# Rotary step by exchanged partition blocks, value products in groups of six, and a self-attention product with stationary values, in a four-block attention kernel on one core

## Chip, cores and metric

The kernel runs on one core of one Trainium2 chip. The metric is the device time of one execution in microseconds (us); less is better. The program works through 32 batches one after another in a software pipeline, so that one execution holds the whole computation.

## What is computed

Four blocks follow one another for each of 32 batches. `x` is 100 x 128 per batch, `ctx` is 1444 x 128, everything is float32.

```python
# L0: RMS norm, 16 heads of 64, rotary position, 64-wide segments, 16 persistent keys and a pooled memory key; then a gated feed-forward
ang = jnp.repeat(pos[:, None].astype(jnp.float32) * inv[None, :], 2, axis=-1)
def rope(t):
    z = t.reshape(t.shape[:-1] + (-1, 2))
    rh = jnp.stack([-z[..., 1], z[..., 0]], axis=-1).reshape(t.shape)
    return t * cos + rh * sin
# L1: cross-attention of x on ctx (1444 keys, 16 heads of 8), residual, layer norm
# L2: attention(ln32(x), ln32(x), ...): self-attention over the 100 rows, 16 heads of 8
#     attention(ln32(x), context, ...): cross-attention on ctx, 16 heads of 8; then a gated feed-forward
# L3: softmax(x @ ctx.T) @ ctx, added to x
x = _L0_xattn_ref(x, ctx_1024, ...)
x = _L1_xattn_ref(x, ctx_1024, ctx_1024, ...)
x = _L2_xattn_ref(x, ctx_1024, ...)
x = _L3_xattn_ref(x, ctx_1024)
```

The rotary step pairs neighbouring components 2i and 2i+1 of each head. Since queries and keys are both turned and only their product is used, any one order of the 64 components serves, if queries, keys and persistent keys share it.

## The kernel before

**Pipeline.** The work of a batch is cut into streams (`local` is L0, `prep1`/`stacks1`/`maxima1`/`cross1`/`pv1` belong to L1 and to L2's self-attention, `keys2`/`queries2`/`values2`/`maxima2`/`cross2`/`pv2` to L2's cross-attention, `final` to L2's end and L3). `LAGS` says how many batches a stream lags behind `local`, so one iteration holds L0 of one batch beside L1, L2 and L3 of up to four earlier ones. There are 4 iterations that fill the pipeline (`fill0` to `fill3`), 28 of the loop (7 rounds of 4, with a barrier of all engines after each round), and 4 that drain it.

**Order.** Each engine runs its queue in order. For each engine and stream, `PLACES` holds a table of numbers: ticks of the stream and the place at which each stands. `merged` sorts the steps of all streams of an engine by place and issues them in that order. So the table decides what stands behind what on TensorE (PE), ScalarE (ACT), VectorE (DVE), GpSimd (POOL) and SyncE's DMA queue (SP). Data dependences are semaphore waits that the steps issue themselves.

**The two large cross-attentions.** 96 units per iteration (48 of each cross-attention, `USTEPS`), each of four heads by 128 keys. `scores` (L1687) writes a unit into one of two halves of the PSUM tile `unit`; ScalarE's `exp` (L2022) takes it to one of `PROBS` = 9 buffers `prob`; `values` (L1704) multiplies four heads at once in four column tiles of 32, into `pv_acc`. `weighted` issues them in groups of `PV_UNITS` = 4 units, so 24 groups per iteration. A third user of PE is `rowmax` (L1647, 78 per iteration), whose bank VectorE reads for row maxima (L2217).

**Rotary step.** For each of 8 pairs of heads, PE computes four products of the normalised rows (100 and one pooled row, 101 columns) into one bank of `bank_l` (L1746): queries and keys from `w_qkv`, and both again from `w_rot`, a copy of the weights with neighbouring columns swapped. VectorE multiplies the first half by cosines (L2320) and the second by signed sines (L2321); GpSimd adds them into `qT0` (in the tile `wide0`) and `kbd0` (L2507, L2512).

**Self-attention of L2** (in `cross1`). Scores (L1845), maximum and difference (VectorE), exp (ScalarE), then PE transposes the unnormalised probabilities (L1852), ScalarE moves them to `probT`, and PE takes 16 products with the probabilities stationary and 8 columns of values moving (L1859):

```python
last = mm(bank("os")[0:T, h * DH:(h + 1) * DH], probT[0:T, h, :], vs[:, h * DH:(h + 1) * DH], start=True, stop=True)
```

VectorE multiplies by the reciprocal sums (L2405), PE transposes, ScalarE moves (`osT`), and one product with `wo1` (L1610) gives `outs`, from which VectorE makes `x4`. The next iteration's `queries2` begins with `x4`.

## Time and profile before

| | |
|---|---|
| time before, median of 3 runs | 3829.46 us (3827.8 to 3835.3) |
| the profiled execution, its own time | 3833.17 us |
| its span, first to last instruction | 3831.4 us |
| mean granted TensorE clock | 0.979 of full speed |
| PE busy | 3590.9 us |
| DVE busy | 3069.5 us |
| ACT busy | 2346.2 us |
| POOL busy | 1307.4 us |

"Busy" is the time in which at least one instruction of the engine was under way. A row of the timeline gives the start, the duration, the engine, the line, what was written from what, and how many instructions were merged; the start of the next row on the same engine tells how long the engine was kept. A float32 product shows as two records (two LDWEIGHTS and two MATMUL), a bfloat16 product as one.

### The profile page before, as it was taken

Reading aid. Unit: us, or ns where it says so; the run is one execution under the profiler, and the core shown is the slowest. Engines: PE = TensorE matmul, PEld = TensorE weight load, DVE = VectorE, ACT = ScalarE, POOL = GpSimd, SP = SyncE. Lnnn points to the kernel's source line nnn. Section 1 sums busy time; section 2 is a strip of 40 time slices with the busy share of each in tenths; the row PEclk is TensorE's granted clock in tenths of the full one; section 3 lists DMA queues with packets and bytes.
Section 4 is the critical chain, followed back from the end, with each engine's and each line's share of the span. In section 5 each row is a group of like instructions: output and inputs, shape, how many; then the busy total and the mean of one; then the engine's idle time right before and its main releaser. Section 6 shows DMA issues by size and latency. Waiting matters only on the chain. (4 is left out here: it accounts for less than half of the span.)

```text
span 3831.4 us, 118093 instructions
## 1 busy us (share of the span) xinstructions
PE 3590.9 (94%) x45824; PEld 2591.2 (68%) x45824; DVE 3069.5 (80%) x7110; ACT 2346.2 (61%) x5089; POOL 1307.4 (34%) x1898
## 2 busy tenths in 40 slices
PE   4799999999999999999999999999999999999987
PEld 3566777667676667767766677776777666776654
DVE  2687888888888888888888888887888878888763
ACT  1356666666666666666666666666666666666653
POOL 2532443332333333333333244333234333333210
PEclk9999999999999999999999999999999999999997
DMA  2243343454433444434444434344343444444422
GB/s 89 63 102 101 88 104 99 112 122 96 113 90 96 116 112 103 115 87 95 110 112 122 96 101 99 92 124 112 94 122 89 95 110 112 114 104 110 107 67 47
DMA packets 229262, 387.16 MB, mean 101 GB/s; under 512 B 120310, under 2 KB 129384, under 8 KB 228444
## 3 DMA queue, kind: packets, MB, share of 16 engines
q1 hardware_dynamic: 228700, 379.48, 39.9%
q8 instruction: 375, 6.14, 0.7%
q14 instruction: 187, 1.53, 0.2%
HBM read 301.58 MB, written 77.53 MB: 99 GB/s over the span
## 5 line engine op out<-in xcount | busy, mean ns | idle before, releaser
L2022 ACT ACTIVATE prob<-unit 128x400 f32<-128x400 f32 x3072 | 1422.1, 502 | 547.3 <-PE unit L1687 510.9
L2217 DVE TENSOR_REDUCE mx<-rowmax 128x1 f32<-128x481 f32 (+3 forms) x2496 | 1537.6, 649 | 159.7 <-PE rowmax L1647 153.6
L1687 PE MATMUL unit<-q_stack,k_stack 128*128 128x200 bf16 x6144 | 914.3, 254 | 82.7 <-ACT prob L2022 43.2
L1647 PE MATMUL rowmax<-khi,q_rows 128*128 128x481 bf16 (+3 forms) x2496 | 816.2, 373 | 35.3 <-DVE q_rows L2210 19.5
L1687 PEld LDWEIGHTS unit<-q_stack,k_stack 128*128 128x128 bf16 x6144 | 517.6, 99 | 443.7 <-ACT prob L2022 191.4
L1704 PE MATMUL pv_acc<-prob,v_aug 128*9 128x100 f32 x24576 | 669.8, 252 | 2.0 <-ACT v_aug L1993 1.1
L1704 PEld LDWEIGHTS pv_acc<-prob,v_aug 128*9 128x9 f32 x24576 | 497.0, 91 | 166.7 <-issue 115.9
L1647 PEld LDWEIGHTS rowmax<-khi,q_rows 128*128 128x128 bf16 (+1 forms) x2496 | 235.8, 102 | 239.9 <-DVE mx L2217 112.2
L2482 POOL TENSOR_TENSOR kf<-kf,khi 128x481 f32<-128x481 f32 (+1 forms) x192 | 211.8, 1103 | 339.5 <-ACT kf L1980 335.0
L2507 POOL TENSOR_TENSOR wide<-rope_a,rope_b 128x100 f32<-128x100 f32 x256 | 101.5, 397 | 589.4 <-DVE rope_b L2321 586.7
L2524 POOL TENSOR_TENSOR sm<-sm,stat_local 100x468 f32<-100x468 f32 x128 | 123.7, 966 | 285.6 <-DVE stat_local L2338 285.3
L2486 POOL TENSOR_TENSOR klo<-kf,kmid 128x481 bf16<-128x481 f32 (+1 forms) x192 | 211.4, 1101 | 15.4
L2512 POOL TENSOR_TENSOR kbd<-rope_a,rope_b 64x101 f32<-64x101 f32 x512 | 202.7, 396 | 40.1
L1746 PEld LDWEIGHTS bank_l<-xnT,w_qkv 128*128 128x128 f32 x1024 | 150.0, 196 | 37.5 <-DVE rope_b L2321 14.3
L1991 ACT ACTIVATE v_aug<-bank_s 128x512 f32<-128x512 f32 (+1 forms) x192 | 107.9, 562 | 99.0 <-PE bank_s L1623 96.9
L1746 PE MATMUL bank_l<-xnT,w_qkv 128*128 128x101 f32 x1024 | 158.5, 278 | 6.4 <-DVE rope_b L2321 6.0
L1746 PE MATMUL bank_l<-xnT,w_rot 128*128 128x101 f32 x1024 | 160.2, 280 | 0.0
L2465 POOL TENSOR_TENSOR stat_queries<-stat_queries,minus_half 100x1 f32<-100x1 f32 x32 | 17.9, 559 | 369.9 <-DVE stat_queries L2154 369.9
L1746 PEld LDWEIGHTS bank_l<-xnT,w_rot 128*128 128x128 f32 x1024 | 138.9, 197 | 0.0
L1957 ACT ACTIVATE sm<-bank_s 100x481 f32<-100x481 f32 (+1 forms) x96 | 54.9, 572 | 126.7 <-PE bank_s L1929 126.7
L1760 PE MATMUL bank_l<-kbd,wide 128*100 128x234 f32 x512 | 126.2, 370 | 5.2 <-DVE sm L2335 4.1
L2518 POOL TENSOR_TENSOR sm<-sm,stat_local 100x468 f32<-100x468 f32 x128 | 123.8, 977 | 14.3 <-DVE stat_local L2326 14.2
(198 smaller groups left out, 5909.4 us busy)
## 6 DMA issues: line engine op xcount, KB each, us to landing
k_stack<-k_parts SPq DMA_DIRECT2D x1536, 90.2 KB, 3.7
ctxT<-in_ctxT SPq DMA_DIRECT2D x160, 722.0 KB, 4.7
k_parts<-khi SPq DMA_DIRECT2D x64, 361.0 KB, 3.3
k_parts<-kmid SPq DMA_DIRECT2D x64, 361.0 KB, 3.8
k_parts<-klo SPq DMA_DIRECT2D x64, 361.0 KB, 3.9
ctxN<-in_ctx_main SPq DMA_DIRECT2D x32, 704.0 KB
q_stack<-q_parts SPq DMA_DIRECT2D x768, 12.5 KB
q_stack<-mrow SPq DMA_DIRECT2D x128, 0.8 KB
```

The lines of the kernel that those rows point to most:

```text
L1647: mm(rowmax[0:w, (n + L) % 2, 0:cw], flat[:, t * P:t * P + w], kpart[L, "hi"][:, at:at + cw], start=True, stop=True).then_inc(*up(f"max{L} ...
L1687: last = mm(unit[:, u % 2, i * 2 * T:(i + 1) * 2 * T], k_stack[:, p, at:at + P], qs[:, 2 * p * T:2 * (p + 1) * T], start=True, stop=True)
L1704: last = mm(pv_acc[32 * j:32 * j + VW, g * T:(g + 1) * T], v_aug[L][:, c, VW * h:VW * (h + 1)], prob[ring(L, u)][:, j * T:(j + 1) * T], st ...
L1746: last = mm(bank("qk", p)[:, n * W:(n + 1) * W], w[:, at + p * P:at + (p + 1) * P], xnT[:], start=True, stop=True)
L1760: last = mm(bank("score0", g)[0:T, i * 2 * KEYS0:(i + 1) * 2 * KEYS0], qT0[:, p, :], kbd0[:, p].rearrange("p j k -> p (j k)"), start=True, ...
L2022: nc.scalar.activation(prob[ring(L, u)][:], unit[:, u % 2, 0:GROUP * T], ACT.Exp, scale=scale).then_inc(*up(f"prob{L}", 1))
L2217: v.tensor_reduce(mx[L][0:w, t, s:s + 1], rowmax[0:w, (n + L) % 2, 0:K_CUTS[s][1]], AX.X, ALU.max).then_inc(*up(f"max{L}_read", 1))
L2482: g.tensor_tensor(f, f, hi, ALU.subtract).then_inc(*up(f"k{L}_r", 1))
L2486: g.tensor_tensor(lo, f, mid_, ALU.subtract).then_inc(*up(f"k{L}_lo", 1))
L2512: g.tensor_tensor(kbd0[q, p, j, 0:W], ra[q, W:2 * W], rb[q, W:2 * W], ALU.add).then_inc(*up("roped", 1))
L2518: g.tensor_tensor(d, d, by_head(sta[0:T, 32 + 4 * n:36 + 4 * n]), ALU.mult).then_inc(*up("prob0", 1))
L2524: g.tensor_tensor(d, d, by_head(sta[0:T, 16 + 4 * n:20 + 4 * n]), ALU.subtract).then_inc(*up("shifted0", 1))
```

## The change

It makes three edits, and the tables of places are new throughout.

1. **Rotary step.** The columns of the query and key weights are put in another order on the host: within a head, the 32 even components first, then the 32 odd ones. `w_rot` is gone. PE computes two products per pair of heads instead of four, and one bank holds two pairs, so there are 4 steps instead of 8. ScalarE copies the bank in four pieces of 32 partitions, each piece to the neighbouring block of 32 (0 and 1 exchanged, 2 and 3 exchanged), into `rope_b`. VectorE then multiplies the bank by cosines and `rope_b` in place by sines, for two pairs at once. GpSimd's additions stay.
2. **Value products in sixes.** `PV_UNITS` is 6 and `PROBS` is 12, so there are 16 groups per iteration.
3. **Self-attention.** GpSimd multiplies the probabilities by the reciprocal sums before they are transposed (VectorE now makes sums and reciprocals group by group). PE takes 16 products with 8 columns of values stationary and 100 columns moving, four heads in four column tiles. ScalarE copies the result in four pieces of 8 partitions into `pv`, and four products with `wo1`, spread to the same partitions on the host, accumulate `outs`. The transpose `osT` and VectorE's multiplication are gone.

Beside these, `y` and `x6` share a buffer, so the wait for the store of the batch before stands ahead of the writing of `x6`.

```diff
-        ("probTs", 4, "act", "cross1"), ("os", 1, "dve", "cross1"), ("osT", 1, "act", "cross1"), ("outs", 1, "dve", "cross1")],
+        ("probTs", 4, "act", "cross1"), ("os", 1, "act", "cross1"), ("outs", 1, "dve", "cross1")],
...
-PROBS = 9
-PV_UNITS = 4
+PROBS = 12
+PV_UNITS = 6
...
-                [5, 6, 10, 12, 14, 16, 18, 20, 22, 24, 26, 28, 30, 32, 34, 36, 38, 40, 42, 44, 46, 48, 50, 57, 62,
-                 64, 66, 71],
+                [5, 6, 10, 12, 16, 20, 24, 28, 30, 32, 34, 36, 38, 40, 42, 44, 46, 48, 50, 57, 62, 64, 66, 71],
+                [4.187, 9.266, 11.03, 11.959, 16.75, 21.54, 26.33, 31.121, 33.397, 35.673, 37.467, 39.26, 41.388,
...
-        w_rot = sb("w_rot", [P, 2 * E0])
-        wo1 = sb("wo1", [P, D])
+        wo1 = sb("wo1", [P, 4, D])
-        rope_a = sb("rope_a", [P, 2, 2 * (T + 1)])
-        rope_b = sb("rope_b", [P, 2, 2 * (T + 1)])
+        rope_a = sb("rope_a", [P, 2, 2, 2 * (T + 1)])
+        rope_b = sb("rope_b", [P, 2, 2, 2 * (T + 1)])
-        y = sb("y", [T, D])
+        y = x6
...
-                    for p in range(PAIRS):
-                        yield 12 + 2 * p
-                        if p == 0:
+                    for n in range(PAIRS // 2):
+                        yield 12 + 4 * n
+                        if n == 0:
                             pe.wait_ge(*nth("xn_out", 1))
                             pe.wait_ge(*nth("mem_out", 1))
-                        bank_free(pe, "qk", p)
-                        for n, (w, at) in enumerate(((w_qkv, 0), (w_qkv, E0), (w_rot, 0), (w_rot, E0))):
-                            last = mm(bank("qk", p)[:, n * W:(n + 1) * W], w[:, at + p * P:at + (p + 1) * P], xnT[:],
-                                      start=True, stop=True)
+                        bank_free(pe, "qk", n)
+                        for i in range(2):
+                            for j, at in enumerate((0, E0)):
+                                p = 2 * n + i
+                                last = mm(bank("qk", n)[:, (2 * i + j) * W:(2 * i + j + 1) * W],
+                                          w_qkv[:, at + p * P:at + (p + 1) * P], xnT[:], start=True, stop=True)
                         last.then_inc(*up("qk", 1))
...
-                        pe.wait_ge(*nth("exps", g + 1))
+                        pe.wait_ge(*nth("probs", g + 1))
...
-                        last = mm(bank("os")[0:T, h * DH:(h + 1) * DH], probT[0:T, h, :], vs[:, h * DH:(h + 1) * DH], start=True, stop=True)
+                        g, j = h // 4, h % 4
+                        last = mm(bank("os")[32 * j:32 * j + DH, g * T:(g + 1) * T], vs[:, h * DH:(h + 1) * DH], probT[0:T, h, :],
+                                  start=True, stop=True)
                     last.then_inc(*up("os", 1))
-                    yield 86
-                    transpose("osT", on["cross1"][:], D, T, *nth("os_out", 1))
                     yield 88
-                    project("outs", oT["cross1"][:], wo1[:], T, D, *nth("osT_out", 1))
+                    pe.wait_ge(*nth("os_out", 1))
+                    bank_free(pe, "outs")
+                    for g in range(4):
+                        last = mm(bank("outs")[0:T, 0:D], pv[:, g * T:(g + 1) * T], wo1[:, g, :], start=(g == 0), stop=(g == 3))
+                    last.then_inc(*up("outs", 1))
...
-                    was(act, "cross1", "pv1T", 1)
+                    was(act, "cross1", "outs", 1)
...
+                    W = T + 1
+                    for n in range(PAIRS // 2):
+                        yield 13 + 4 * n
+                        act.wait_ge(*nth("qk", n + 1))
+                        if n >= 2:
+                            act.wait_ge(*nth("roped", 6 * (n - 1)))
+                        for q in range(4):
+                            into, out_of = slice(32 * q, 32 * q + 32), slice(32 * (q ^ 1), 32 * (q ^ 1) + 32)
+                            last = nc.scalar.activation(rope_b[into, n % 2], bank("qk", n)[out_of, 0:4 * W].rearrange(
+                                "p (i w) -> p i w", i=2), ACT.Copy)
+                        last.then_inc(*up("swapped", 1))
...
-                    move("osT", 0, oT["cross1"][:], bank("osT")[:, 0:T])
+                    act.wait_ge(*nth("os", 1))
+                    for j in range(4):
+                        q = slice(32 * j, 32 * j + DH)
+                        last = nc.scalar.activation(pv[q, :], bank("os")[q, 0:4 * T], ACT.Copy)
+                    last.then_inc(*up("os_out", 1))
...
-                    for p in range(PAIRS):
-                        yield 13 + 2 * p
-                        dve.wait_ge(*nth("qk", p + 1))
-                        if p >= 2:
-                            dve.wait_ge(*nth("roped", 3 * (p - 1)))
-                        v.tensor_tensor(rope_a[:, p % 2, :], bank("qk", p)[:, 0:2 * W], cos2[:], ALU.mult)
-                        v.tensor_tensor(rope_b[:, p % 2, :], bank("qk", p)[:, 2 * W:4 * W], sin2[:], ALU.mult).then_inc(*up("qk_out", 1))
+                    both = lambda t: t.unsqueeze(1).to_broadcast([P, 2, 2 * W])
+                    for n in range(PAIRS // 2):
+                        yield 14 + 4 * n
+                        dve.wait_ge(*nth("swapped", n + 1))
+                        v.tensor_tensor(rope_a[:, n % 2], bank("qk", n)[:, 0:4 * W].rearrange("p (i w) -> p i w", i=2),
+                                        both(cos2[:]), ALU.mult).then_inc(*up("qk_out", 1))
+                        v.tensor_tensor(rope_b[:, n % 2], rope_b[:, n % 2], both(sin2[:]), ALU.mult).then_inc(*up("turned", 1))
...
+                    def own_sums(g):
+                        dve.wait_ge(*nth("exps", g + 1))
+                        r = stat["cross1"][0:T, 32 + 4 * g:36 + 4 * g]
+                        link(v.tensor_reduce(r, sm[:, 4 * g:4 * g + 4, 0:T], AX.X, ALU.add))
+                        v.reciprocal(r, r).then_inc(*up("rsums", 1))
...
+                        if g:
+                            yield 72.3 + 1.8 * g
+                            own_sums(g - 1)
...
-                    sums("cross1", T, "s")
-                    yield 85
-                    dve.wait_ge(*nth("rsums", 1))
-                    dve.wait_ge(*nth("os", 1))
-                    v.tensor_tensor(on["cross1"][:].rearrange("p (h d) -> p h d", d=DH), bank("os")[0:T, 0:D].rearrange("p (h d) -> p h d", d=DH),
-                                    wide(stat["cross1"][0:T, 32:48], DH), ALU.mult).then_inc(*up("os_out", 1))
+                    own_sums(3)
...
+                    left(dve, "stored")
...
-                        yield 14 + 2 * p
-                        pool_eng.wait_ge(*nth("qk_out", p + 1))
+                        yield 15 + 2 * p
+                        pool_eng.wait_ge(*nth("qk_out", p // 2 + 1))
...
+                        pool_eng.wait_ge(*nth("turned", p // 2 + 1))
...
+                        pool_eng.wait_ge(*nth("rsums", g + 1))
+                        d = sm[:, 4 * g:4 * g + 4, 0:T]
+                        g_ = stat["cross1"][0:T, 32 + 4 * g:36 + 4 * g]
+                        nc.gpsimd.tensor_tensor(d, d, g_.unsqueeze(2).to_broadcast([T, 4, T]), ALU.mult).then_inc(*up("probs", 1))
...
+    cos, sin = (t.reshape(DH0 // 2, 2, W).swapaxes(0, 1).reshape(DH0, W) for t in (cos, sin))
...
+def _by_quadrant(w):
+
+    out = np.zeros((4, P // 4, 4, D), w.dtype)
+    out[:, :DH] = w.reshape(4, 4, DH, D).transpose(1, 2, 0, 3)
+    return out.reshape(P, 4, D)
...
-    swapped = qkv[:, :2 * E0].reshape(D, E0, 2)[:, :, ::-1].reshape(D, 2 * E0)
+    parted = qkv[:, :2 * E0].reshape(D, 2 * H, DH0 // 2, 2).swapaxes(2, 3).reshape(D, 2 * E0)
...
-        "w_qkv": qkv, "w_rot": swapped,
+        "w_qkv": np.concatenate([parted, qkv[:, 2 * E0:]], axis=1),
```

The table of places moves instructions on every engine. ScalarE's queue, second iteration of a loop round, at the rotary step of `local` (`khi`, `kf`: keys of L1; `prob`: exp of a unit; `sm<-bank_s`: L3's scores). Before:

```order
L2022 ACTIVATE prob<-unit 128x400 x5
L1979 ACTIVATE khi<-bank_s,cols 128x482
L1980 ACTIVATE kf<-bank_s,cols 128x482
L1957 ACTIVATE hT_final<-bank_s 128x100
L2022 ACTIVATE prob<-unit 128x400 x2
L1957 ACTIVATE sm<-bank_s 100x482
L1957 ACTIVATE sm<-bank_s 100x481
L2022 ACTIVATE prob<-unit 128x400 x2
L1957 ACTIVATE sm<-bank_s 100x481
L2022 ACTIVATE prob<-unit 128x400 x3
L1979 ACTIVATE khi<-bank_s,cols 128x481
L1980 ACTIVATE kf<-bank_s,cols 128x481
```

and in the change:

```order
L1973 ACTIVATE khi<-bank_s,cols 128x482
L1974 ACTIVATE kf<-bank_s,cols 128x482
L2032 ACTIVATE rope_b<-bank_l 32x404 x4
L2016 ACTIVATE prob<-unit 128x400 x2
L1973 ACTIVATE khi<-bank_s,cols 128x481
L1974 ACTIVATE kf<-bank_s,cols 128x481
L2016 ACTIVATE prob<-unit 128x400 x2
L2032 ACTIVATE rope_b<-bank_l 32x404 x4
L1951 ACTIVATE hT_final<-bank_s 128x100
L2016 ACTIVATE prob<-unit 128x400 x4
L1951 ACTIVATE sm<-bank_s 100x482
L2032 ACTIVATE rope_b<-bank_l 32x404 x4
```

Three of the four blocks of four copies (L2032) stand here between moves of keys and exps; the fourth follows after two more rows.

PE's queue at the same place (x2 counts products; `bank_l<-xnT` is the rotary step's). Before:

```order
L1911 MATMUL bank_s<-hT_final,wf 128x100 x4
L1687 MATMUL unit<-q_stack,k_stack 128x200 x2
L1746 MATMUL bank_l<-xnT,w_qkv 128x101 x2
L1746 MATMUL bank_l<-xnT,w_rot 128x101 x2
L1647 MATMUL rowmax<-khi,q_rows 128x481
L1647 MATMUL rowmax<-khi,q_rows 128x482
L1687 MATMUL unit<-q_stack,k_stack 128x200 x2
L1704 MATMUL pv_acc<-prob,v_aug 9x100 x16
L1687 MATMUL unit<-q_stack,k_stack 128x200 x4
L1911 MATMUL bank_s<-hT_final,wf 128x100 x4
L1687 MATMUL unit<-q_stack,k_stack 128x200 x4
L1647 MATMUL rowmax<-khi,q_rows 128x481 x2
```

and in the change:

```order
L1635 MATMUL rowmax<-khi,q_rows 128x481
L1635 MATMUL rowmax<-khi,q_rows 128x482
L1736 MATMUL bank_l<-xnT,w_qkv 128x101 x4
L1635 MATMUL rowmax<-khi,q_rows 128x481
L1911 MATMUL bank_s<-wf,hid 100x128 x4
L1675 MATMUL unit<-q_stack,k_stack 128x200 x4
L1635 MATMUL rowmax<-khi,q_rows 128x481
L1635 MATMUL rowmax<-khi,q_rows 128x482
L1604 MATMUL bank_s<-ctxT,w 128x481
L1675 MATMUL unit<-q_stack,k_stack 128x200 x4
L1635 MATMUL rowmax<-khi,q_rows 128x481
L1736 MATMUL bank_l<-xnT,w_qkv 128x101 x4
```

The products with `w_rot` are gone, and a step of four `w_qkv` products stands where two of each stood, half as often.

PE's queue at the end of the iteration, with the self-attention product (L1859 before, L1850 now) and `outs`. Before:

```order
L1852 MATMUL bank_c<-ident,sm 100x100 x4
L1687 MATMUL unit<-q_stack,k_stack 128x200 x2
L1623 MATMUL bank_s<-w,ctxT 128x128 x4
L1687 MATMUL unit<-q_stack,k_stack 128x200 x2
L1859 MATMUL bank_c<-vs,probT 100x8 x16
L1605 MATMUL bank_s<-ident,mxm 3x128
L1704 MATMUL pv_acc<-prob,v_aug 9x100 x16
L1605 MATMUL bank_c<-ident,junk_cross 128x100
L1623 MATMUL bank_s<-w,ctxT 128x128 x4
L1610 MATMUL bank_c<-wo,oT_cross 100x128
L1802 MATMUL bank_l<-w_ff,hid 100x128 x3
```

and in the change:

```order
L1842 MATMUL bank_c<-ident,sm 100x100 x4
L1675 MATMUL unit<-q_stack,k_stack 128x200 x4
L1635 MATMUL rowmax<-khi,q_rows 64x482
L1850 MATMUL bank_c<-probT,vs 8x100 x16
L1635 MATMUL rowmax<-khi,q_rows 64x481
L1692 MATMUL pv_acc<-prob,v_aug 9x100 x24
L1792 MATMUL bank_l<-w_ff,hid 100x128 x3
L1635 MATMUL rowmax<-khi,q_rows 64x481
L1857 MATMUL bank_c<-wo,pv 100x128 x4
L1593 MATMUL bank_s<-ident,mxm 3x128
```

The transpose of `junk_cross` (`osT`) is gone, `outs` is four products (L1857) instead of one, and a group of 24 value products (six units) stands between the self-attention product and `outs`.

## Rows read from the trace of the kernel before

**Rows 1.** The page, part 1: busy time and share of the span

```profile
PE 3590.9 (94%) x45824; PEld 2591.2 (68%) x45824; DVE 3069.5 (80%) x7110; ACT 2346.2 (61%) x5089; POOL 1307.4 (34%) x1898
```

**Rows 2.** Windows: one iteration, then four; busy per engine, granted clock, DMA

```profile
993.10:1105.50 112.40, 109.05 (x1435) 79.42 (x1433) 95.43 (x223) 73.23 (x159) 40.63 (x60) 1.00 0.43 106
...
880.90:1334.80 453.90, 438.56 (x5734) 319.52 (x5733) 382.15 (x890) 293.50 (x637) 162.91 (x237) 0.99 0.43 105
```

**Rows 3.** Waits of PE in 993 to 1105 us: us, times, longest

```profile
PE unit L1687 <- ACT prob L2022: 1.5, 2, 1.2
```

**Rows 4.** Timeline of PE, one pair of heads in the rotary step

```profile
1061.42 0.61 PE L1746 MATMUL bank_l<-xnT,w_rot 128*128 128x101 f32 x4
1061.87 0.34 PE L1687 MATMUL unit<-q_stack,k_stack 128*128 128x200 bf16 x2
```

**Rows 5.** PE: one value group, two groups adjoining, and the page's group

```profile
1062.13 0.87 PE L1704 MATMUL pv_acc<-prob,v_aug 128*9 128x100 f32 x32
1062.94 0.27 PE L1605 MATMUL bank_s<-ident,mxm 128*4 128x128 f32 x1
...
1107.10 1.56 PE L1704 MATMUL pv_acc<-prob,v_aug 128*9 128x100 f32 x64
1108.59 0.52 PE L1687 MATMUL unit<-q_stack,k_stack 128*128 128x200 bf16 x4
...
L1704 PEld LDWEIGHTS pv_acc<-prob,v_aug 128*9 128x9 f32 x24576 | 497.0, 91 | 166.7 <-issue 115.9
```

**Rows 6.** Timeline of PE at the self-attention product, `osT` and `outs`

```profile
1030.34 2.91 PE L1859 MATMUL bank_c<-vs,probT 100*100 100x8 f32 x32
1033.11 0.27 PE L1605 MATMUL bank_s<-ident,mxm 128*3 128x128 f32 x1
...
1034.11 0.30 PE L1605 MATMUL bank_c<-ident,junk_cross 100*128 100x100 f32 x1
1034.25 1.08 PE L1623 MATMUL bank_s<-w,ctxT 128*128 128x128 f32 x8
1035.17 0.38 PE L1610 MATMUL bank_c<-wo,oT_cross 128*100 128x128 f32 x2
1035.39 0.82 PE L1802 MATMUL bank_l<-w_ff,hid 114*100 114x128 f32 x6
```

**Rows 7.** Groups by line: busy us, mean ns, idle before, releasers

```profile
L2022 ACT ACTIVATE prob<-unit 128x400 f32<-128x400 f32 x3072 | 1422.1, 502 | 547.3 <-PE unit L1687 510.9 <-issue 2.0 <-PE pv_acc L1704 1.1
...
L2518 POOL TENSOR_TENSOR sm<-sm,stat_local 100x468 f32<-100x468 f32 x128 | 123.8, 977 | 14.3 <-DVE stat_local L2326 14.2
...
L2321 DVE TENSOR_TENSOR rope_b<-bank_l,sin 128x202 f32<-128x202 f32 x256 | 90.8, 355 | 0.0
...
L2399 DVE TENSOR_TENSOR sm<-bank_c,stat_cross 100x400 f32<-100x400 f32 x128 | 73.5, 574 | 4.4
...
L2007 ACT ACTIVATE pv<-pv_acc 9x400 f32<-9x400 f32 x128 | 63.4, 495 | 37.5 <-PEq L2575 24.9 <-PE pv_acc L1704 3.6 <-issue 2.8
```

**Rows 8.** Windows: the rotary stretch of that iteration

```profile
1056.00:1086.00 30.00, 29.92 (x337) 21.36 (x336) 26.70 (x60) 17.49 (x35) 14.65 (x25) 1.00 0.40 109
```

**Rows 9.** Line L2190: duration ns least/median/most, first and last start

```profile
L2190 DVE TENSOR_TENSOR x<-junk_cross,x_kept x32: 291/1024/1060, 217.4 to 3684.1; 100x128 f32<-100x128 f32 x32
...
L2190 DVE TENSOR_TENSOR x<-junk_final,x_kept x32: 291/292/293, 368.9 to 3792.6; 100x128 f32<-100x128 f32 x32
```

**Rows 10.** Timeline of PE at the head of an iteration

```profile
1037.75 0.74 PE L1687 MATMUL unit<-q_stack,k_stack 128*128 128x200 bf16 x4 [1.20 <-ACT prob L2022]
...
1044.85 0.57 PE L1647 MATMUL rowmax<-khi,q_rows 128*128 128x482 bf16 x2 [0.69 <-DVE q_rows L2210]
```

**Rows 11.** Timeline of PE in the first filling iteration, two pairs

```profile
36.62 1.18 PE L1746 MATMUL bank_l<-xnT,w_qkv 128*128 128x101 f32 x4 [0.74 <-DVE rope_b L2321]
...
39.38 1.18 PE L1746 MATMUL bank_l<-xnT,w_qkv 128*128 128x101 f32 x4 [0.73 <-DVE rope_b L2321]
```

**Rows 12.** Timeline of DVE: the wait for the weights

```profile
24.17 0.26 DVE L1343 COPY v_aug<-cols 128x16 f32<-128x16 f32 x2 [10.61 <-DMA kbd<-in_pm_k]
```

337 lines of the change are left out of this document (155 added, 182 removed), and 815 rows, old and new, of the table PLACES.

## The prediction

> **What bounds the kernel now.** The page's busy shares come first [rows 1]: TensorE (PE) is busy for 94% of the span, VectorE (DVE) for 80%, ScalarE (ACT) for 61%, GpSimd (POOL) for 34%. A share is an average, so the second view is one iteration of the loop between two stores [rows 2]: it lasts 112.4 us, with PE busy for 109.1 at a granted clock of 1.00 (the 2.4 GHz level), DVE for 95.4, ACT for 73.2, POOL for 40.6. Four iterations take 453.9 us, 4.3 more than four times 112.4: the barrier after each round. The waits of PE in that iteration are short, the longest group 1.5 us [rows 3]. So PE is the bound, and what is to be read of it is how long a step keeps it: the distance from a row's start to the next row's start, since the ends of products overlap with what follows.
>
> **TensorE, per iteration of the loop.** (a) Rotary step: the products with `w_rot` of one pair keep PE from 1061.42 to 1061.87 [rows 4], 0.45 us; eight pairs give 3.6 us removed. The `w_qkv` products stay. (b) Value groups: 32 records keep PE for 0.81 us, 64 adjoining records for 1.49 [rows 5], so the second group added 0.68 and a group that stands alone pays 0.13 us on top. The page puts 115.9 us of idle weight loading before such groups down to issue; over 32 x 22 entries (22, since two pairs adjoin) that is 0.16 us each, partly covered by the product before. Per entry saved the price is thus between 0.13 and 0.29; I take 0.17, as most of the second part overlaps. The entries fall from 22 to 16: 1.0 us removed. (c) Self-attention: the 16 products keep PE for 2.77 us [rows 6]. In their new shape they are like the value products (9 columns stationary, 100 moving, four column tiles): 0.68 for 32 records and one entry, 0.9 us; 1.9 removed. `osT` kept PE for 0.14. `outs` kept it for 0.22 and becomes eight records of 128 columns, for which the eight of L1623 took 0.92 [rows 6]; 0.7 added. Together 1.3 removed. The sum is 3.6 + 1.0 + 1.3 = 5.9 us per iteration, if PE stays the bound throughout.
>
> **ScalarE.** Added are 16 copies of 32 partitions x 404 and 4 of 8 x 400, less one small move. The nearest row is the copy of 9 partitions x 400 out of PSUM, 0.495 us each [rows 7], or 0.46 each back to back, as the exps show (1422.1 us over 3072). That is 20 x 0.46 = 9.2 us, so ACT goes to about 82 us of an iteration: not the bound by its sum.
>
> At this place the Trainium skill speaks against the change: "TensorEngine Tiling (Array Packing)", section "PSUM Bottleneck", says that after TensorE is sped up by column tiles the copies out of PSUM may become what limits. By that rule edit (c) alone would gain nothing, as its four copies, about 1.9 us by the trace, are as long as what the tiles save.
>
> **VectorE.** Rotary step: 16 multiplications of 202 columns at 0.355 [rows 7] go, 5.7 us; 8 of 404 columns come, the nearest row 0.574 for 400 columns [rows 7], 4.6 us. The multiplication of `on` goes (a 128-wide operation takes 0.29 [rows 9]), and three more small reciprocals come (between nothing and three times 0.29; I take 0.5). Net 0.9 less: about 94.5 us.
>
> **GpSimd.** Four multiplications of 400 columns, by 0.977 for 468 columns [rows 7] 0.83 each, 3.3 us. POOL has 70 us to spare [rows 2], so the sum costs nothing; the cover is that the transposes wait for `probs` at the end of the iteration, where each group is 0.9 us later after its exp, and value groups and row maxima stand between. If that cover were gone, it would cost PE up to 3.3 us.
>
> **Where not all of it is collected.** In the stretch that holds all eight pairs of heads, 30 us long, PE is busy 29.9, DVE 26.7, ACT 17.5 [rows 8]. The change takes 3.6 from PE and 1.1 from DVE, and gives ACT its 16 copies, 7.4 us. If the stretch shrank by all of 3.6, to 26.4, ACT would be busy 24.9 of it (94%) and DVE 25.6 (97%), in a place where PE waits for both: scores alternate between two halves of `unit`, row maxima between two banks, and a block of four copies holds every exp behind it on ACT for 1.85 us, while PE makes a unit's scores in 0.17. And `rope_b` now goes PE, ACT, DVE, POOL instead of PE, DVE, POOL, with the bank freed only after ACT and DVE. Bounds for what is given back here: nothing (the new order puts enough other products beside each block), and 4 x 1.85 = 7.4 us (PE stands still for every block). I take 1.9, about half a microsecond a block, since 0.17 + 1.2 us of other products (row maxima, a value group, keys) stand beside each block in the new order. So 5.9 - 1.9 = 4.0 us per iteration remain. The head of the iteration, where PE waits for exps and for `q_rows` [rows 10] (1.20 and 0.69 us), keeps its length: `x4`, on which it hangs, comes after shorter products (1.9, and `osT` and the multiplication of `on`, 0.4) but longer copies and `outs` (1.6 + 0.7), which is even. `pv` must be free of `outs` before it takes the next sums of `pv_acc`; `outs` stands ahead of them on PE anyway. The store, now waited for before `x6`, was issued an iteration earlier: nothing.
>
> A second rule speaks against the new multiplication of `rope_b` in place, both of whose inputs lie in SBUF. The trace shows such a case: the same addition takes 0.29 us at one place and 1.02 in the median at another, where POOL works beside it [rows 9]. The Trainium skill, "SBUF — State Buffer", section "Who interferes with whom", gives that rule: a VectorE instruction with two SBUF inputs and a GpSimd instruction that reads SBUF block each other. By the row, 0.73 us for each of four blocks would be 2.9 us of DVE; by the sum without it, 0. I keep half, 1.5 us, inside the 1.9.
>
> **Filling and draining.** In the first filling iteration a pair takes 2.76 us (36.62 to 39.38) [rows 11], all of it chain. Two pairs after the change: eight records (2.0), four copies (1.85), one multiplication (0.57), three handovers (0.4), 4.8 instead of 5.5: 4 x 0.7 = 3 us. The other seven outer iterations hold part of what a loop iteration holds: some 11 us together. The weights arrive before 24.17 us [rows 12]; 1 MB less of them, 0.2 MB more of `wo1`, I put at 2 us (0 to 4). Together 16.
>
> **Sum.** 28 x 4.0 + 16 = 128 us. The profiled execution took 3833.2 us (span 3831.4), 3.7 above the median of 3829.5. From it 3705; from the median 3702, which is the forecast.
>
> **Rivals.**
> (A) *All is collected*: PE stays the only bound and gives back nothing. For it: PE's waits are 1.5 us now [rows 3], and ACT has 39 us free in an iteration. Against it: the 94 and 97% above. 28 x 5.9 + 18 = 183, 3646 us.
> (B) *VectorE takes over*: 94.5 us of work plus its own waits for links and PE (17 us now [rows 2]) leave PE at its mercy; only 2 us per iteration come in. For it: 97% in the rotary stretch, 1.02 us beside POOL [rows 9]. Against it: these 17 us are mostly waits for a late PE, which shrink with it. 28 x 2.0 + 12 = 68, 3761 us.
> (C) *Slower*: the blocks of copies stall PE. Each of the four blocks holds the exps for 1.85 us; if PE stood still for all of it, 7.4 us, and for two of POOL's late `probs`, 1.7, the iteration would be 9.1 - 5.9 = 3.2 us longer: 28 x 3.2 = 90, less 5 for the outer iterations, gives 3914. It decides from 1.5 us of standstill a block on (5.9 / 4). Against it: the order places them one at a time between keys and exps.
> (D) *The change doesn't do what it says*: groups of six save no entry, since PE waits for the sixth exp instead (up to 0.46 us for each of the two added units, 16 groups). Then 1.0 is not gained and up to some 3 lost in places without cover; the result falls between forecast and (B), near 3735 us.
>
> **How the numbers follow.** Forecast 0.55; (A) 0.15; (B) 0.12; (D) 0.13; (C) 0.05. From 3646 of (A) to 3761 of (B): the range leaves the outer half of each out, 3650 to 3760. About 0.2%, 8 us, is what a measurement of this kernel can tell from no change. Faster by more: all but (C) and a tail of (B): 0.94. Within: 0.02. Slower: 0.04, (C) less its mild part.
>
> **What the profile of the changed kernel would show.** An iteration of 108.4 us between stores where it was 112.4 (106.5 by (A), 110.4 by (B)); no row with `w_rot`, 16 value groups per iteration of 48 records that keep PE for 1.15 us each; a self-attention product of 0.9 us and `outs` of 0.9; 512 copies into `rope_b` of 0.45 to 0.55 us; ACT near 82 us, DVE near 94.5; waits of PE for ACT and DVE up by 1 to 3 us per iteration, at the blocks of copies. The prediction is wrong if copies of 32 partitions to another block take far more than 0.5 us, if the granted clock in the loop leaves 1.00, or if PE's waits grow by over 5.9 us.

## The result: 3797.9 us, and the profile after

The changed kernel takes 3797.9 us in the median of four runs (3789.2 to 3799.3), the kernel before 3830.1 in four. The ratio is 0.991, with a 95% interval of 0.9895 to 0.9925. So the change gives 32 us where 128 were forecast, and the time lies outside the range. The profiled span fell from 3831.4 to 3797.5 us, 33.9.

Part 1 of the page after, busy time and share of the span, answers to [rows 1]:

```profile
PE 3450.6 (91%) x44960; PEld 2427.1 (64%) x44960; DVE 3065.5 (81%) x6918; ACT 2608.1 (69%) x5697; POOL 1422.1 (37%) x2026
```

PE's busy time fell by 140.3 us and the span by 33.9, so PE's idle time rose by 106.4. DVE's sum hardly moved (4.0 us less over the whole run, where 0.9 in each iteration was forecast). One ordinary iteration (one without a barrier) after, between two stores as in [rows 2], with busy time per engine, granted clock and DMA share:

```profile
645.56:755.46 109.90, 104.65 (x1407) 74.21 (x1407) 95.53 (x217) 81.23 (x178) 44.22 (x64) 1.00 0.43 108
```

Where in the program the 33.9 us lie is read off the stores, taken at VectorE's row that writes the output of a batch. The first is 1.9 us earlier after the change (424.84 for 426.74), the stretch behind the 28th is 2.8 us shorter, and the 27 iterations between the two take 3032.1 us for 3061.3. Of these, 21 are ordinary: 110.6 us in the mean after, between 108.8 and 114.4, against 112.5 before, 1.9 less each. Six hold a barrier: 118.2 for 116.4, 1.8 *more* each.

Who makes PE wait says the list of waits of PE over the whole span (us in total, times, longest), here its head:

```profile
PE unit L1675 <- PEq L2588: 53.9, 8, 7.8
PE rowmax L1635 <- DVE mx L2219: 42.1, 138, 1.3
PE unit L1675 <- ACT prob L2016: 38.5, 117, 1.4
PE bank_l L1593 <- DVE xs_local L2168: 33.6, 3, 26.1
PE bank_c L1593 <- DVE xs_cross L2170: 29.2, 29, 1.2
PE bank_s L1593 <- DVE qf L2200: 12.9, 13, 2.4
PE rowmax L1635 <- DVE q_rows L2212: 11.3, 28, 1.6
```

The same view of the kernel before:

```profile
PE unit L1687 <- PEq L2575: 24.2, 8, 3.4
PE rowmax L1647 <- DVE mx L2217: 11.2, 39, 1.3
```

It has 24.2 us in 8 for the barrier (`<- PEq`), 11.2 for `mx`, 43.2 for `prob`, 35.5 for `xs_local`, 19.5 for `q_rows`, and no row for `xs_cross` or `qf`. So 29.7 us more are lost at the barriers, 30.9 for row maxima, 29.2 for `xs_cross`, 12.9 for `qf`; 4.7, 1.9 and 8.2 less at the other three. That is 87.9 of the 106.4; the rest lies in small groups.

**The barrier.** SyncE's queue before a barrier, then PE's (start, length, operation; in brackets the idle time ahead of a row and what ended it):

```profile
793.41 3.33 SPq L1458 DMA_DIRECT2D k_stack<-k_parts  x6
796.95 0.33 SPq L1577 DMA_DIRECT2D out<-x  x1
797.47 0.35 SPq L1451 DMA_DIRECT2D k_parts<-khi  x1
797.87 0.42 SPq L1451 DMA_DIRECT2D k_parts<-kmid  x1
798.33 0.60 SPq L1451 DMA_DIRECT2D k_parts<-klo  x1
799.03 2.57 SPq L1469 DMA_DIRECT2D q_stack<-mrow  x3
801.65 0.56 SPq L1471 DMA_DIRECT2D q_stack<-mrow  x1
```

```profile
798.46 0.27 PE L1593 MATMUL bank_s<-ident,mxm 128*3 128x128 f32 x1 [0.25 <-DVE mxm L2230]
806.01 0.84 PE L1675 MATMUL unit<-q_stack,k_stack 128*128 128x200 bf16 x4 [7.27 <-PEq L2588]
```

PE has issued its last product of the round at 798.5. SP is then at the last of three parkings of keys, and three groups of maxima (four DMAs) stand behind it. The new order puts the store, the parkings and two of the three groups at places 108.3 to 111.3, behind the last key stacks at 104.7, whose keys come late; in the order before they stood at 70.5, 103.3, 105.5 and 106.1, ahead of these stacks (107.9). PE restarts 3.8 us after SP's last row ends. In the kernel before the restart comes 4.0 us after SP's last row too (805.56 and 1.00, then 810.52), but PE's own last product ends at 807.2, and it stands still for 3.3.

**`qf`.** In 17 of the 32 iterations DVE waits for the DMA that parks the first memory's queries (`q_parts`). In the iteration from 534 us it is issued right behind five loads of `ctx` and lands 6.5 to 7.6 us after its issue; in the same iteration of the kernel before it landed after 1.5 to 2.1. PE waits behind `qf` for 1.4 us there.

**`xs_cross`.** DVE and, below it, POOL at the head of an iteration:

```profile
543.32 0.65 DVE L2219 TENSOR_REDUCE mx<-rowmax 128x1 f32<-128x481 f32 x1
544.07 1.21 DVE L2170 TENSOR_SCALAR xs_cross<-x,stat_cross 100x128 f32<-100x128 f32 x1
```

```profile
543.48 0.55 POOL L2471 TENSOR_TENSOR stat_cross<-stat_cross,minus_half 100x1 f32<-100x1 f32 x1 [1.85 <-DVE stat_cross L2163]
544.09 1.10 POOL L2488 TENSOR_TENSOR kf<-kf,khi 128x482 f32<-128x482 f32 x1
```

An operation that takes 0.35 us in the median takes 1.21 when POOL's subtraction runs with it, and the transpose behind it is late by 1.19. The two are bound together: POOL's power of the variance (543.48) releases both. They meet in 29 of the 32 iterations. In 24 of them `xs_cross` takes 1.11 to 1.28 us; it starts up to 0.101 us ahead of the subtraction there, once behind it. In the other five it starts 0.104 to 0.108 us ahead and keeps its 0.35, and the subtraction takes 1.20 for 1.10.

**Row maxima.** Here the waits are mostly not in brackets, since the trace models a product's end and a stalled one looks busy. What shows them is a row's slot, from its start to the next start. Summed over the iteration above (and the one of the kernel before from 651.73 to 764.11): the rotated products had 3.64 us and have none; the self-attention product 2.77 and has 0.80; `outs` with the transpose before it 0.42 and has 1.37; value products 19.07 and 18.39; the scores 22.58 and 21.42. But the 78 row-maximum products had 18.14 and have 20.70 (21.3 in the mean of the ordinary iterations at the full clock), and the two rows of `probT,val`, behind one of which PE waits for `xs_cross`, 1.68 and 2.94. In the rotary stretch after:

```profile
724.33 1.03 PE L1736 MATMUL bank_l<-xnT,w_qkv 128*128 128x101 f32 x8
725.20 0.79 PE L1635 MATMUL rowmax<-khi,q_rows 128*128 128x481 bf16 x2
725.83 0.97 PE L1923 MATMUL bank_s<-ctxT,hT_final 128*100 128x481 f32 x2
726.63 0.83 PE L1635 MATMUL rowmax<-khi,q_rows 128*128 128x481 bf16 x2
727.30 0.51 PE L1675 MATMUL unit<-q_stack,k_stack 128*128 128x200 bf16 x4
```

and the same mixture in the kernel before:

```profile
731.46 0.97 PE L1929 MATMUL bank_s<-ctxT,hT_final 128*100 128x481 f32 x2
732.27 0.57 PE L1647 MATMUL rowmax<-khi,q_rows 128*128 128x481 bf16 x2
732.68 0.58 PE L1746 MATMUL bank_l<-xnT,w_qkv 128*128 128x101 f32 x4
```

A pair keeps PE for 0.63 and 0.67 us where it kept it for 0.41. DVE works there without a gap on scans of 0.6 us each, and there are two banks: so the second product of a pair seems to wait for the scan of the one before. What the forecast needs of [rows 7] otherwise came as it said (groups by line: busy us, mean ns, idle before):

```profile
L1692 PE MATMUL pv_acc<-prob,v_aug 128*9 128x100 f32 x24576 | 628.1, 250 | 5.6 <-issue 2.8 <-ACT prob L2016 2.4 <-ACT v_aug L1987 0.2
L1692 PEld LDWEIGHTS pv_acc<-prob,v_aug 128*9 128x9 f32 x24576 | 503.7, 91 | 109.3 <-issue 64.5 <-ACT prob L2016 38.6
L2032 ACT ACTIVATE rope_b<-bank_l 32x404 f32<-32x404 f32 x512 | 254.9, 498 | 30.9 <-PE bank_l L1736 18.9
...
L2561 POOL TENSOR_TENSOR sm<-sm,stat_cross 100x400 f32<-100x400 f32 x128 | 107.2, 857 | 109.1 <-DVE stat_cross L2395 109.1
L2323 DVE TENSOR_TENSOR rope_b<-rope_b,sin 128x404 f32<-128x404 f32 x128 | 80.7, 630 | 0.0
L2321 DVE TENSOR_TENSOR rope_a<-bank_l,cos 128x404 f32<-128x404 f32 x128 | 72.5, 567 | 21.3 <-ACT rope_b L2032 21.2
```

### The profile page after: what moved, and what is told of

The parts are those of the page before. It is cut to its first block and busy times, and to the rows that moved or that the text cites. A ratio compares the mean times of both kernels' runs of the same rounds, so it can differ in the third digit from the quotient of the medians.

```text
span 3797.5 us, 116816 instructions
## 1 busy us (share of the span) xinstructions
PE 3450.6 (91%) x44960; PEld 2427.1 (64%) x44960; DVE 3065.5 (81%) x6918; ACT 2608.1 (69%) x5697; POOL 1422.1 (37%) x2026
## 5 line engine op out<-in xcount | busy, mean ns | idle before, releaser
L1675 PE MATMUL unit<-q_stack,k_stack 128*128 128x200 bf16 x6144 | 916.2, 254 | 103.1 <-PEq L2588 53.9
L1635 PE MATMUL rowmax<-khi,q_rows 128*128 128x481 bf16 (+3 forms) x2496 | 861.2, 374 | 62.4 <-DVE mx L2219 42.1
L1692 PE MATMUL pv_acc<-prob,v_aug 128*9 128x100 f32 x24576 | 628.1, 250 | 5.6 <-issue 2.8
L1692 PEld LDWEIGHTS pv_acc<-prob,v_aug 128*9 128x9 f32 x24576 | 503.7, 91 | 109.3 <-issue 64.5
L1635 PEld LDWEIGHTS rowmax<-khi,q_rows 128*128 128x128 bf16 (+1 forms) x2496 | 244.9, 101 | 316.3 <-DVE mx L2219 253.6
L2032 ACT ACTIVATE rope_b<-bank_l 32x404 f32<-32x404 f32 x512 | 254.9, 498 | 30.9 <-PE bank_l L1736 18.9
L1736 PEld LDWEIGHTS bank_l<-xnT,w_qkv 128*128 128x128 f32 x1024 | 135.2, 197 | 30.2 <-issue 13.5
L2561 POOL TENSOR_TENSOR sm<-sm,stat_cross 100x400 f32<-100x400 f32 x128 | 107.2, 857 | 109.1 <-DVE stat_cross L2395 109.1
L1736 PE MATMUL bank_l<-xnT,w_qkv 128*128 128x101 f32 x1024 | 137.7, 279 | 9.9 <-DVE rope_a L2321 9.6
L2001 ACT ACTIVATE pv<-pv_acc 9x400 f32<-9x400 f32 x128 | 63.4, 495 | 115.7 <-PEq L2588 68.2
```

The costliest lines, as they stand in the source:

```text
L1635: mm(rowmax[0:w, (n + L) % 2, 0:cw], flat[:, t * P:t * P + w], kpart[L, "hi"][:, at:at + cw], start=True, stop=True).then_inc(*up(f"max{L} ...
L1675: last = mm(unit[:, u % 2, i * 2 * T:(i + 1) * 2 * T], k_stack[:, p, at:at + P], qs[:, 2 * p * T:2 * (p + 1) * T], start=True, stop=True)
L1692: last = mm(pv_acc[32 * j:32 * j + VW, g * T:(g + 1) * T], v_aug[L][:, c, VW * h:VW * (h + 1)], prob[ring(L, u)][:, j * T:(j + 1) * T], st ...
L1736: last = mm(bank("qk", n)[:, (2 * i + j) * W:(2 * i + j + 1) * W], w_qkv[:, at + p * P:at + (p + 1) * P], xnT[:], start=True, stop=True)
L2032: last = nc.scalar.activation(rope_b[into, n % 2], bank("qk", n)[out_of, 0:4 * W].rearrange("p (i w) -> p i w", i=2), ACT.Copy)
```

## Experiments

Each ratio is against the kernel before, run on the same chip in the same job. The changed kernel was timed in the first job alone (3797.9); the kernel before took 3830.1 to 3833.2 in the four jobs, so a difference to the changed kernel is good to some 3 us beside the intervals.

**1. SyncE's queue.** In the loop's table for `sync` the ready items go ahead of the last key stacks:

```diff
 "final":    [0.3, 37]                 -> [5.062, 108.342]
+                                      -> [5.062, 92.8]
 "maxima1":  [19.85, 32, 44.15, 56.3]  -> [73.603, 110.742, 111.342, 111.942]
+                                      -> [73.603, 87.5, 103.5, 111.942]
 "keys2":    [105]                     -> [108.942]
+                                      -> [96.5]
```

> The changed kernel with another order on SyncE's queue in the loop alone: the store, the parking of the keys of L2 and the maxima of groups 1 and 2 stand ahead of the last stacking of keys, not behind it. Theory of the tail: in the changed kernel PE stands still for 7.3 us at each barrier (3.3 before the change), because SyncE issues four maxima, the store and three key parts after its last stacking, until 3.5 us after PE is done. Then two of these issues are left behind the end, and PE stands still for 5.0 to 5.8 us at each of the 7 barriers of the loop: 10 to 16 us faster than the changed kernel (3797.9), 3782 to 3788. Rival (VectorE's own end or the barrier itself sets this time): within 4 us of 3798.

3772.7 us, 0.984 (0.9829 to 0.9856): 25 us faster than the changed kernel, more than expected. The idle time at the barriers is 39.5 us in 8 (longest 5.4), 14.4 less, as foreseen. In the changed kernel and here PE restarts 3.7 to 3.8 us after SP's last row at every barrier but the last (3.3), but here it stands still for 5.4 us instead of 7.3. The rest I had not foreseen: no row of `DVE qf` is left among PE's waits, where there were 12.9 us. The parking of queries takes as long to land (6.7 to 7.1 us in the same iteration), but is issued earlier, and has landed when it is asked for.

**2 and 3. Fewer barriers**, in the changed kernel and in the kernel before: `CHAIN = 7` for 4, so four rounds of seven iterations.

> The changed kernel with loop rounds of 7 iterations in place of 4: five barriers instead of eight. Theory of the tail: each barrier costs the changed kernel 7.3 us of standing PE (and some more for a head that starts with empty queues), so three fewer give 22 to 28 us: 3770 to 3776. Rival (the barrier costs both kernels about 4.2 us): 12 us, 3786.

> The kernel before with loop rounds of 7 iterations. A barrier costs it 4.2 us (453.9 against four times 112.4): three fewer give 10 to 14 us, 3816 to 3820. If it gains as much as the changed kernel does by the same edit (22 or more), the theory of the tail is wrong.

The changed kernel takes 3770.2 us, 0.983 (0.9818 to 0.9848), 28 less; its barriers cost 28.2 us of idle time in 5 for 53.9 in 8. The kernel before takes 3834.1, 1.000 (0.9994 to 1.0012): its barriers cost 14.7 in 5 for 24.2 in 8, and nothing of it arrives. My expectation of 10 to 14 us there missed. The stores show where the gain went: the 24 ordinary iterations take 112.8 us in the mean for 112.5, 8 us in all, and the 28th takes 4.0 more. Seven of the 24 hold a stretch at the lower clock and take 113.2 to 114.0; the kernel before has two such in 21. Why longer rounds do this is open. What the two show together is that the dear barrier is one of the new order.

**4 and 5. VectorE's scans halved**, in the changed kernel and in the kernel before:

```diff
-v.tensor_reduce(mx[L][0:w, t, s:s + 1], rowmax[0:w, (n + L) % 2, 0:K_CUTS[s][1]], AX.X, ALU.max
+v.tensor_reduce(mx[L][0:w, t, s:s + 1], rowmax[0:w, (n + L) % 2, 0:240], AX.X, ALU.max
```

> The changed kernel with VectorE's row maxima taken over 240 of the 481 columns (part of the computation is left out: the maxima of the other columns). PE's products are the same. It takes some 78 x 0.25 = 19.5 us of VectorE's work out of an iteration. Theory V (what PE gave up inside an iteration is lost to waits for VectorE, which is busy for 86% of it, by row maxima that come in pairs): PE's idle time falls towards that before the change, 3 us or more per iteration, 85 us or more: below 3713. Rival L (ScalarE with its copies holds the scores up): under 30 us, above 3768.

> The kernel before with row maxima that VectorE takes over the first 240 of 481 or 482 columns (the rest of each row is left out of the maximum), the counterpart of the same edit in the changed kernel, which took 36 us off it. Theory R (the change has made VectorE's row maxima late: TensorE's idle before the row maximum's products behind VectorE is 11.2 us in 39 before and 42.1 in 138 after): here it gives little, 5 to 15 us, 3815 to 3825. Rival S (VectorE's load costs both kernels the same): 30 to 40 us, 3790 to 3800.

After: 3762.1 us, 0.982 (0.9803 to 0.9833), 36 less, between the two theories. In the mean of 20 ordinary iterations at the full clock, the slots of the row-maximum products fall from 21.3 to 19.7, those of the scores rise by 1.0, and an iteration is 1.2 us shorter. Before: 3852.6 us, 1.005 (1.0035 to 1.0069), 20 *more*, which neither theory had. Less work on VectorE made that kernel slower; its mean granted clock is 0.961 for 0.979, and an iteration that takes 114.6 us has a stretch at the half level, 1.2 GHz (window, busy per engine, granted clock):

```profile
688.80:692.80 4.00, 4.00 (x45) 3.99 (x43) 2.24 (x7) 2.27 (x5) 0.00 (x0) 0.97 0.37 114
692.80:696.80 4.00, 4.00 (x46) 3.37 (x47) 0.51 (x2) 0.25 (x1) 0.00 (x0) 0.50 0.39 94
696.80:700.80 4.00, 3.56 (x20) 2.83 (x19) 2.03 (x8) 3.04 (x8) 0.08 (x1) 0.68 0.60 196
```

In the kernel before 19 of the 21 ordinary iterations hold no such stretch, and they take 112.4 us. Here 18 of 21 hold one, and take 113.5 in the mean; the three that keep their clock take 111.6. So where the clock stays, shorter scans give 0.8 us in this kernel too, for 1.2 in the changed one, and the falls take more than that away. Of the row-maximum slots they take 0.3 us here (18.1 to 17.9), for 1.6 there.

**6. No key subtraction beside `xs_cross`.** Experiment 1 with one wait more on GpSimd:

```diff
 for n in range(3):
     yield 99.5 + 2 * n
+    if n == 0:
+        other(pool_eng, "cross1", "xs_cross1", 2)
     key_piece(2, n)
```

> The changed kernel with the queue order of the first experiment (0.984 of the kernel before), and one wait more on GpSimd: its first subtraction of the second memory's keys (100 to 130 GpSimd instructions into the iteration, 1.10 us) starts only when VectorE's xs_cross of the same iteration is written. In the changed kernel these two run together: xs_cross then takes 1.21 us where it takes 0.34 alone, and the trace shows TensorE's transpose behind it idle for 29.2 us in 29 iterations (none in the kernel before). Theory P (the two engines stand in each other's way and TensorE pays): xs_cross takes 0.34 again, TensorE's idle before that transpose falls to under 10 us, and the time falls by 18 to 26 us below the first experiment, to about 3748 to 3755. Rival Q (the wait is hidden time that only changes its name: VectorE's next operation is the late one): TensorE's idle moves to the next product behind VectorE, and the time stays within 6 us of 3773.

3749.9 us, 0.979 (0.9771 to 0.9803), 23 less than experiment 1. The line of `xs_cross`, least, median and most of 64 (ns), half of which stand at the place in question, in the changed kernel and then here:

```profile
L2170 DVE TENSOR_SCALAR xs_cross<-x,stat_cross x64: 336/347/1282, 216.7 to 3652.3; 100x128 f32<-100x128 f32 x64
```

```profile
L2170 DVE TENSOR_SCALAR xs_cross<-x,stat_cross x64: 339/346/348, 217.5 to 3606.0; 100x128 f32<-100x128 f32 x64
```

PE's wait behind it falls from 28.3 to 8.6 us, 19.7 of the 23. Theory P holds. The Trainium skill, "SBUF — State Buffer", section "Who interferes with whom", names `tensor_scalar` among the VectorE operations that can take the ports shared with GpSimd, where the other engine then blocks. The trace agrees in that one of the two is long whenever they meet (24 times VectorE, five times GpSimd). That it is the ports rests on that section; the experiment shows that the two must not meet.

**7. No copies on ScalarE.** The changed kernel without the 512 copies; VectorE multiplies by cosines and sines straight from the bank, and the exchange is left out.

```diff
-nc.scalar.activation(rope_b[into, n % 2], bank("qk", n)[out_of, 0:4 * W] ..., ACT.Copy)
-v.tensor_tensor(rope_b[:, n % 2], rope_b[:, n % 2], both(sin2[:]), ALU.mult)
+v.tensor_tensor(rope_b[:, n % 2], bank("qk", n)[:, 0:4 * W] ..., both(sin2[:]), ALU.mult)
```

> The changed kernel without ScalarE's 512 copies between partition blocks (254.9 us of its time, 8 in each iteration); VectorE multiplies by cosines and by sines straight from the bank, and the exchange is left out of the computation. Theory T (ScalarE is far from its bound: 81 of 110 us): the waits for the exponentials (38.5 us in 117) fall by less than half, and the time lies within 15 us of the changed kernel, 3783 to 3800. Rival U (the copies delay exponentials in the rotary stretch and TensorE pays for most of them): 3 us or more in each iteration, 3700 or below.

3779.6 us, 0.986 (0.9846 to 0.9879): 18 less for 255 us of ScalarE, near theory T. PE's waits for exponentials are unchanged (40.2 us in 114). So the blocks of copies, the forecast's main reason for giving time back, are worth 0.6 us an iteration by the medians. The profiled run was the slowest of its four (3790.4), and its ordinary iterations are 0.1 us shorter than those of the changed kernel.

**8. No sines on VectorE.** The changed kernel without L2323; GpSimd adds the copies unmultiplied. The line in the changed kernel, least, median and most of 128 (ns):

```profile
L2323 DVE TENSOR_TENSOR rope_b<-rope_b,sin x128: 566/570/1243, 36.9 to 3434.6; 128x404 f32<-128x404 f32 x128
```

> The changed kernel without VectorE's 128 multiplications by the sines (0.63 us each, 2.5 in each iteration); GpSimd adds what ScalarE copied, unmultiplied (left out of the computation). Theory V (VectorE sets the rotary stretch): 1 to 1.8 us in each iteration, 3740 to 3766. Rival W (TensorE sets it; VectorE's slack is real): within 12 us of 3798.

3797.7 us, 0.991 (0.9891 to 0.9924): nothing. Theory V falls: 81 us less on VectorE (128 rows of 630 ns) change nothing, while halving the scans gave 36. In this run an iteration of 113.6 us holds 8 us at a granted clock of 0.79; the iterations at its sides, 109.4 and 110.4, are no faster than those of the changed kernel. What counts of VectorE is thus the time from a row-maximum product to the end of its scan, not VectorE's sum.

**9. The rotated products alone**, left out of the kernel before.

```diff
-for n, (w, at) in enumerate(((w_qkv, 0), (w_qkv, E0), (w_rot, 0), (w_rot, E0))):
+for n, (w, at) in enumerate(((w_qkv, 0), (w_qkv, E0))):
-v.tensor_tensor(rope_b[:, p % 2, :], bank("qk", p)[:, 2 * W:4 * W], sin2[:], ALU.mult)
+v.tensor_tensor(rope_b[:, p % 2, :], bank("qk", p)[:, 0:2 * W], sin2[:], ALU.mult)
```

> The kernel before without its 1024 products by the rotated weights (the order of everything else stays; VectorE multiplies the unrotated half by the sines instead, so its load stays; the exchange is left out of the computation). It measures what the rotary part of the change can give on TensorE at most. Theory F (the prediction's term: two of four products of a step, 3.6 us of TensorE in each iteration, on the path): 32 times 3.6 is 115 us, so about 3715. Rival G (TensorE pays for them what their rows show, 160 us): 3670. Rival H (VectorE's 95 us and the waits behind it are close behind TensorE, so that little of it arrives): 3750 to 3790.

3821.6 us, 0.997 (0.9958 to 0.9983): 10 us, and an ordinary iteration takes 112.6 us, no less than before, in spite of 3.6 us of work gone. The trace shows a loss of its own, behind the self-attention product with its 8 columns (PE, then the windows with the clock):

```profile
680.56 2.91 PE L1859 MATMUL bank_c<-vs,probT 100*100 100x8 f32 x32
683.33 0.27 PE L1605 MATMUL bank_s<-ident,mxm 128*3 128x128 f32 x1
683.52 1.17 PE L1704 MATMUL pv_acc<-prob,v_aug 128*9 128x100 f32 x32
684.63 0.43 PE L1605 MATMUL bank_c<-ident,junk_cross 100*128 100x100 f32 x1
684.85 1.96 PE L1623 MATMUL bank_s<-w,ctxT 128*128 128x128 f32 x8
```

```profile
680.80:684.50 3.70, 3.70 (x64) 3.36 (x63) 1.27 (x5) 1.17 (x3) 0.00 (x0) 0.93 0.67 144
684.50:688.30 3.80, 3.80 (x28) 3.49 (x21) 0.72 (x3) 1.65 (x5) 0.00 (x0) 0.62 0.47 103
```

The eight products of L1623 take 1.96 us where they took 1.08 [rows 6]: the half level. All 21 ordinary iterations have such a stretch, where the kernel before has it in two. By the following row maxima this iteration is 1.6 us late against the kernel before, and at the last rotary step still 0.2: the first five steps win 1.4 us together, the last three nothing. What PE no longer does comes back in other slots: in the mean of the 21, those of the row-maximum products are 1.3 us longer and those of `w_qkv` 0.4, in an order that is as before. (The nine iterations of experiment 11 that keep their clock show the same 1.3 and 0.4.)

**10. The same without the sines**, GpSimd adding the cosines' half to itself.

> The kernel before without its rotated products and without VectorE's 256 multiplications by the sines (0.35 us each, 2.8 in each iteration); GpSimd adds the cosines' half to itself, so that its load stays, and the rotation is left out of the computation. Without the rotated products alone the kernel before became only 10 us faster (3822 for 3832): in its trace the first four steps of an iteration give TensorE 2.9 us, the last four nothing, while VectorE works there without a gap, and TensorE's granted clock is at its half for 3.4 us behind the self-attention product where it was full before. Theory V (VectorE sets the rotary stretch, so that TensorE's saved products could not arrive): 1.2 to 2 us more in each iteration, 3760 to 3785. Rival W (the saved time is lost to the clock and to the order elsewhere, VectorE is not what holds it): within 12 us of 3822.

3818.7 us, 0.997 (0.9951 to 0.9979): theory V falls here too. But one of the 21 ordinary iterations (523.0 to 633.7 us) keeps its clock, and takes 110.7 us; those with one fall take 112.3 to 112.7, those with two or a longer one 113.0 to 113.6. So a fall costs some 1.7 us here, and in the one iteration without it 1.7 of the 3.64 arrive (the sines are gone there too). In that iteration row-maximum slots are 1.07 us longer and those of `w_qkv` 0.51: 1.6 of the missing 1.9 are waits in those slots.

**11. Work added against the clock.** Experiment 9 with two products of 384 columns among the 32 records, results unused.

```diff
+if h in (5, 10):
+    mm(bank("os")[0:T, 128:512], qss[:], kb[:, 0:384], start=True, stop=True)
```

> The kernel before without its rotated products (left out of the computation, as in the earlier run that took 3822), and with work put in: two products of 384 columns more among the 32 records of the self-attention product, their results unused. It adds TensorE work of about 0.7 us in each iteration at the one place where, without the rotated products, the granted clock fell to its half for 3.4 us (some 1.7 us lost in each iteration). Theory C (the clock falls there because TensorE streams only 8 columns a product for 2.9 us): the clock stays at its full level in the ordinary iterations, these take 111 to 111.8 us, and the time is 15 to 35 us below 3822 in spite of the added work, 3787 to 3807. Rival D (the fall has another cause, a beat of the throttle or what came before): the dips stay, and the added work makes it slower, 3835 to 3850.

3826.6 us, 0.9985 (0.9975 to 0.9994). The clock no longer falls at the old place in any iteration. In 12 of the 21 ordinary ones it falls some 7 us further on, for as long, and these take 112.7 to 113.7 us, as here:

```profile
684.00:688.00 4.00, 3.26 (x54) 2.83 (x53) 1.94 (x7) 2.10 (x6) 0.00 (x0) 1.00 0.20 37
690.00:694.00 4.00, 3.80 (x48) 2.59 (x47) 2.02 (x10) 2.47 (x7) 0.56 (x1) 0.57 0.02 5
```

The other nine keep their clock from store to store, and take 112.2 to 112.6. One of them as a window:

```profile
1326.20:1438.50 112.30, 108.05 (x1407) 76.56 (x1405) 95.11 (x223) 73.18 (x159) 40.73 (x60) 1.00 0.43 106
```

The added products keep PE for 1.4 us (the 32 records around them for 0.1 less), not for the 0.7 that I had expected. Without that 1.3 the nine would take 111.0 (an estimate), 1.4 less than the kernel before. So with the clock kept, the rotated products alone give 1.4 to 1.7 of 3.64 us, by this experiment and the one before: the clock takes the rest of what arrives, but most of what is missing is missing without it. Neither theory of the clock holds as it was put. The fall at the old place is gone, as C had it, but another stands behind it in more than half of the iterations; what sets that one off stays open.

**12. Value products in fours** in the changed kernel, their places computed anew behind the exponentials (`PV_UNITS = 4`).

> The changed kernel with value products in groups of four blocks (32 records) where it has six (48); their places are set anew, just behind the exponentials they wait for, so the order is not tuned for them. Theory S (a sixth's group saves start-up: the step behind the change was 1.0 us of TensorE in each iteration, and its rows fell by 41.7 us): 15 to 35 us slower than the changed kernel, 3813 to 3833. Rival N (nothing of it arrives): within 8 us of 3798, or faster, where finer groups fill TensorE's waits.

3922.1 us, 1.024 (1.0224 to 1.0258), 124 us slower. That is no price of the start-up: in the mean of the ordinary iterations the value products' slots rise by 1.2 us, but those of the row maxima by 1.6, of the scores by 0.8 and of `wf` by 0.8, and PE's waits for `mx` are 102.2 us in 119. It says how much hangs on the order, and little on sixes.

**13. All three edits.** Experiment 6 with rounds of seven (four rounds in place of seven).

> The changed kernel with SyncE's queue in the order of the first experiment, GpSimd's key subtraction behind VectorE's xs_cross, and rounds of seven iterations (one program for 28 iterations in four launches of the loop where seven rounds of four stood). Queue order and the GpSimd wait together gave 0.979. Theory (the barrier between rounds costs 6 us each, and four less of them are left): 14 to 20 us below 3750, 3730 to 3737. Rival (with the queue in order there is little left at a barrier, or the longer round has slower iterations, as in the kernel before, where rounds of seven gave nothing): 3745 to 3752.

3725.0 us, 0.972 (0.9706 to 0.9739): 107 us faster than the kernel before, 73 faster than the changed kernel, and a little past the theory. Barriers cost 23.2 us in 5, and the granted clock is 0.983.

**14. All three with halved scans.**

> The changed kernel with the three edits that gave 3725 together, and with row maxima that VectorE takes over the first 240 of 481 or 482 columns (the rest of each row is left out of the maximum). In the changed kernel a row-maximum product's slot on TensorE (start to the next start) rose to 20.7 us in an iteration from 18.1, for the same 78 products; this says how much of that is VectorE's scans. Theory E (the scans hold TensorE at these products, apart from the queue and the barrier): as much as in the changed kernel, 30 to 40 us, 3685 to 3695. Rival F (the gains overlap: VectorE's relief was worth its 36 us at the places which the three edits have already mended): 15 us or less, 3710 to 3725.

3685.6 us, 0.9615 (0.9599 to 0.9631): 39 us less than experiment 13. Theory E holds: the scans are a cost of their own, apart from queue, port and barrier. PE's wait for `mx`, 43.1 us in 136 in experiment 13, is down to what the kernel before has:

```profile
PE rowmax L1635 <- DVE mx L2219: 9.5, 39, 1.0
```

## Why the prediction was wrong

The prices of the single steps held. What failed is the step from work removed to time gained. By the slots 5.3 us of the forecast 5.9 were removed from PE in an iteration, and 1.9 arrived: 3.4 were given back where the forecast had 1.9, and at other places than it named. On top of that the barriers, which had no term, and the outer iterations missed.

- **Rotary step, 3.6 us.** The slots of the rotated products sum to 3.64 us and are gone. The size was right. That they would come in was the error: experiments 9 to 11 show that, alone, they give 1.4 to 1.7 us where the clock stays and nothing where it falls, in the order of the kernel before and without a single copy. So a large part of the give-back is no cost of the new order: I take it that shorter steps leave the row maxima less cover, as their slots in experiment 9 say; no run tests that alone.
- **Value groups, 1.0.** Slots fell by 0.68, and idle weight loading put down to issue from 115.9 us to 64.5. A third too high.
- **Self-attention, 1.3.** The product went from 2.77 to 0.80 (0.9 forecast), but `outs` takes 1.37 (0.9 forecast), part of it waiting. 1.0 came in.
- **ScalarE, GpSimd.** 81.2 us in an iteration (82 forecast), copies 498 ns (0.46), the new multiplications on GpSimd 857 ns (0.83). Near enough, and the copies of the rotary step are off the path but for 0.6 us, as experiment 7 shows. By the rule of the Trainium skill, "TensorEngine Tiling (Array Packing)", section "PSUM Bottleneck", the self-attention edit would have gained nothing; its slots gave 1.0 us, so the trace does not agree with it here.
- **VectorE, 0.9 less.** None of it came: 95.5 us for 95.4. The new multiplications cost 567 and 630 ns in the mean (0.574 forecast), but `xs_cross` alone takes 0.87 us more.
- **Where not all is collected: 1.9 us.** This is the step that failed, and for the wrong reason. I looked for the loss at the copies in the rotary stretch, and at the port in `rope_b`. The copies are worth 0.6. The multiplication of `rope_b` does meet GpSimd: 59 of its 128 rows take 0.61 to 1.24 us beside other work of POOL, 7.8 us of VectorE in all or 0.24 in an iteration, where I had kept 1.5 (the line stands at experiment 8); and experiment 8 shows that VectorE's time at this place costs nothing. What hurt was another pair that the new order set side by side, `xs_cross` with a key subtraction: 23 us by experiment 6. The row maxima, which I had only among the work that "stands beside each block", cost 2.56 us in the iteration above by slots. Halving the scans gives 36 and 39 us in all by experiments 4 and 14, 1.2 us in an iteration; but 0.8 of that the kernel before gives too where its clock stays (experiment 5, three iterations), so only part of it is new. And the parked queries cost 12.9 us of waits over the run. The ordinary iteration gave 1.9 us, not 4.0: 44 us of the 96 that are missing, by 21 iterations.
- **The barrier.** The prediction read the barrier's 4.3 us a round [rows 2] and then gave it no term, although the change wrote SyncE's order anew. An iteration with a barrier takes 1.8 us more where 4.0 less was forecast, 35 us of the 96 over six. Experiment 1 shows that the end of SyncE's queue sets the restart, and brings 1.8 of these 5.8 us back (116.5 for 118.2); PE's idle time at the barriers is then 39.5 us, still above the 24.2 of the kernel before.
- **Filling and draining, 16 us.** The two ends gave 4.7. The parts that I had priced by chain came: the weights arrive 1.8 us earlier (22.38 for 24.17, 2 forecast), and two pairs in the first filling iteration take 4.76 us for 5.53 (4.8 forecast). What did not come are the 11 us of the seven other outer iterations, a share of the loop's gain. In the stretch from 100 to 530 us the granted clock is 0.93 for 0.96, for which I had no term; how much of the 11 us that is stays open. The three shortfalls make 90 of the 96; 4 more are the 28th iteration, which lies in the ends here.

Rival (B), with 3761 us and 2 us an iteration, was near in size (1.9 came) and not in mechanism: VectorE does not take over, since freeing 81 us of it changed nothing; its hand-over at two banks does (experiments 4 and 14). I gave the clock one sentence, "if the granted clock in the loop leaves 1.00"; in the changed kernel it does so in one of 21 ordinary iterations, but in experiments 5, 9, 10 and 11 in 12 to 21 of them, so these speak of a kernel with another clock, and only slots of iterations at 1.00 can be compared.

## What to carry over

When work is removed from a bound engine and the order is written anew, price the order as well: for each queue, what stands last before a barrier; for each pair of VectorE and GpSimd operations that one event releases, whether they share ports; for each ring of two buffers, whether there is still enough other work between two products for the reader to finish. Read slots (start to start) and not busy time, since a stalled product looks busy. And before believing an experiment that takes work away, compare the granted clock of its windows.

## What the runs showed of the hardware

- Taking work away can cost clock. The granted clock falls to its half for about 3.4 us or more in 2 of 21 ordinary iterations of the kernel before, in all 21 without the rotated products, in 20 without the sines too, and in 18 with halved scans. In experiment 9 PE shows busy all through the 3.7 us ahead of the fall. Products of 1.4 us put in at the place remove the fall there; another, some 7 us further on, stands in 12 of 21.
- What a fall costs differs by place: iterations with one are longer by 0.7 us in experiment 11, by 0.9 in the kernel before and by 1.7 in experiment 10.
- A VectorE operation of 0.35 us that starts together with a GpSimd subtraction of 1.10 us took 1.11 to 1.28 us in 24 of 29 meetings, up to a lead of 0.101 us. In the other five, with a lead of 0.104 to 0.108 us, it took 0.35 and the subtraction 1.20.
- A small DMA issued right behind five loads of `ctx` landed after 6.5 to 7.6 us, in a stretch with 284 GB/s; in the same iteration of the kernel before it took 1.5 to 2.1. Over the loop it is 5.8 to 8.2 us (3.2 to 5.3 in the first iteration of a round), against 1.5 to 3.0.
- At the barriers PE restarted 3.7 to 3.8 us after SyncE's last DMA had been issued, in the changed kernel and in experiment 1 (3.3 at the last), though SyncE's end lay 1.9 us earlier against PE's in experiment 1.
